# A node-and-edge layer stack: edge terms issued a group ahead, a block-diagonal first product of the gates, and count blocks in rounds of four cells

### What does this kernel compute?

```python
def rel(x):      # layer 0
    h2 = relu(x @ weight1[r] + bias1) @ weight2[r]             # for each relation r
    return relu(segment_sum(h2[src, rel_type] * norm, dst) + bias2)
def attention(x): # layer 1, e = edge_weight1
    a = softmax of e over the edges of one dst
    return elu(segment_sum(x[src] * a, dst))
def propagate(x): # layer 2, twice, with self loops
    return segment_sum(dinv[row] * dinv[col] * x[col], row)
def gated(h):     # layer 3
    gate = silu(edge_attr @ W1.T + b1) @ W2.T + b2             # 40 -> 48 -> 48, every edge
    gate = gate + sum(emb[z[src]] * (emb[z[dst]] @ adaptW.T))  # the edge terms
    msg = gate * h[dst] * (cw * mj)
    x = h + segment_sum(msg, src) / clip(segment_sum(mj, src))
    return layernorm(x) * gamma + beta
```

### What does the change do?

It has three parts. In the first stage the edge terms of group g+1 are made right behind the sums of group g, ahead of the cell counts and rank pieces; VectorE makes the one-hot tiles of group g+1 behind the edge terms of g; and the one-hots of the cell counts have three slots for two. In the gates, the two 40-row products of a quad become one of 104 rows with a block-diagonal weight (its rows between are zeroed once), followed by one Silu over 112 rows for two over 48; the bias `b2` is then taken from one row. The count blocks are gathered and evicted in rounds of four cells for three, in whole PSUM banks, and rounds run across the steps of nine cells. Some saved sums move to another place so that the wider weight has room.

```diff
+HOTS = 3
...
+QUART = 4
 SGROUPS = -(-CELLS // SG)
...
-        c_hot = VQ[:, 2 * TILES:2 * TILES + 2 * GROUP * SLOTS].bitcast(BF16) \
-            .rearrange("p (s k n j) -> p s k n j", s=2, k=2, j=GROUP)
+        c_hot = VQ[:, 2 * TILES:2 * TILES + HOTS * GROUP * SLOTS].bitcast(BF16) \
+            .rearrange("p (s k n j) -> p s k n j", s=HOTS, k=2, j=GROUP)
...
-        ROUNDS = -(-CELLS // TRIO)
+        ROUNDS = -(-CELLS // QUART)
+
+        def counted_by(a):
+
+            return ROUNDS if a == SGROUPS - 1 else (a + 1) * SG // QUART
+
+        def rounds_of(a):
+
+            return range(counted_by(a - 1) if a else 0, counted_by(a)) if 0 <= a < SGROUPS else range(0)
         def count_bank(r):
-            first = REDUCED * SG // TRIO
+            first = -(-REDUCED * SG // QUART)
             return (5, 1)[r % 2] if r < first else 5 if (r - first) % 2 else 4
...
             def blocks_store(a):
-                sp.wait_ge(s_blke, BLKE + min(3 * a + 3, ROUNDS))
+                sp.wait_ge(s_blke, BLKE + -(-min(a * SG + SG, CELLS) // QUART))
                 for d, j0, j1, at in pieces(a):
...
                 ts = tiles_of(k)
                 for j, t in enumerate(ts):
-                    mm = pe.matmul(bank(5, SLOTS, SLOTS), c_hot[:, k % 2, 1, :, j], c_hot[:, k % 2, 0, :, j],
+                    mm = pe.matmul(bank(5, SLOTS, SLOTS), c_hot[:, k % HOTS, 1, :, j], c_hot[:, k % HOTS, 0, :, j],
                                    start=(t == 0), stop=(t == TILES_IN - 1))
...
             def wide_terms(g):
-                def terms(i):
-                    pe.wait_ge(s_ohe, g + 1)
-                    if g >= 1:
-                        pe.wait_ge(s_ejr, g)
-...
+                pe.wait_ge(s_ohe, g + 1)
+                if g >= 1:
+                    pe.wait_ge(s_ejr, g)
+...
+            def sum_fixed(g):
+
                 pe.wait_ge(s_w, 2 * g + 2)
...
             def first_layer(fixed):
                 zero_acc()
+                if fixed:
+                    wide_terms(0)
                 for g in range(GROUPS_IN):
                     if fixed:
-                        sum_fixed(g, wide_terms(g))
+                        sum_fixed(g)
+                        if g + 1 < GROUPS_IN:
+                            wide_terms(g + 1)
                     else:
...
                     pe.wait_ge(s_s, q)
                 at = (q % 2) * QH
-                pe.matmul(bank(4, QH, FEAT), w1T[0:ATTR, :], attr[0:ATTR, c % 2, at:at + QH], start=True, stop=True)
-                pe.matmul(ps[HALF:HALF + FEAT, 4 * BANK:4 * BANK + QH], w1T[HALF:HALF + ATTR, :],
-                          attr[HALF:HALF + ATTR, c % 2, at:at + QH], start=True, stop=True).then_inc(s_sp, 1)
+                if loaded is s_attr:
+                    pe.matmul(bank(4, QH, HALF + FEAT), w1T[:, :], attr[0:HALF + ATTR, c % 2, at:at + QH],
+                              start=True, stop=True).then_inc(s_sp, 1)
+                else:
+                    pe.matmul(bank(4, QH, FEAT), w1T[0:ATTR, 0:FEAT], attr[0:ATTR, c % 2, at:at + QH], start=True, stop=True)
+                    pe.matmul(ps[HALF:HALF + FEAT, 4 * BANK:4 * BANK + QH], w1T[HALF:HALF + ATTR, HALF:HALF + FEAT],
+                              attr[HALF:HALF + ATTR, c % 2, at:at + QH], start=True, stop=True).then_inc(s_sp, 1)
...
                     mm.then_inc(s_nr, 1)
-                def count_cells(r):
-
-                    if not 0 <= r < ROUNDS:
+                def count_cells(a, j0, j1):
+
+                    if not 0 <= a < SGROUPS:
                         return
-                    a, u = divmod(r, SG // TRIO)
-                    pe.wait_ge(s_ohs, a + 1)
-                    pe.wait_ge(s_blke, BLKE + r - 1)
-                    if r == REDUCED * SG // TRIO:
-                        pe.wait_ge(s_rec, QUADS_IN)
-                        pe.matmul(bank(6, SLOTS), zeros_b[:, 0:P], zeros_b[:, 0:SLOTS], start=True, stop=False,
-                                  skip_group_check=True)
-                    for i in range(min(TRIO, CELLS - r * TRIO)):
+                    for j in range(j0, j1):
+                        T = a * SG + j
+                        if T >= CELLS:
+                            continue
+                        r = T // QUART
+                        if j == 0:
+                            pe.wait_ge(s_ohs, a + 1)
+                        if T % QUART == 0:
+                            pe.wait_ge(s_blke, BLKE + r - 1)
+                        if T == REDUCED * SG:
+                            pe.wait_ge(s_rec, QUADS_IN)
+                            pe.matmul(bank(6, SLOTS), zeros_b[:, 0:P], zeros_b[:, 0:SLOTS], start=True, stop=False,
+                                      skip_group_check=True)
                         if a >= REDUCED:
-                            pe.matmul(bank(6, 1, at=cell_dst(r * TRIO + i)), ohK_n[:, a % 2, u * TRIO + i, :], XP1[:, 0, 0, FEAT:EW],
+                            pe.matmul(bank(6, 1, at=cell_dst(T)), ohK_n[:, a % 2, j, :], XP1[:, 0, 0, FEAT:EW],
                                       start=False, stop=False, skip_group_check=True)
-                        mm = pe.matmul(bank(count_bank(r), P, at=i * P), ohS_n[:, a % 3, :, u * TRIO + i], ohK_n[:, a % 2, u * TRIO + i, :],
+                        mm = pe.matmul(bank(count_bank(r), P, at=T % QUART * P), ohS_n[:, a % 3, :, j], ohK_n[:, a % 2, j, :],
                                        start=True, stop=True)
-                    mm.then_inc(s_blk, 1)
+                        if T % QUART == QUART - 1 or T == CELLS - 1:
+                            mm.then_inc(s_blk, 1)
                 hidden(0, s_attr)
                 for q in range(PLACES):
                     for n in steps_at(q):
                         if n < SGROUPS:
                             attend_take(n)
-                        count_cells(3 * (n - 3))
-                        count_cells(3 * (n - 3) + 1)
+                        count_cells(n - 3, 0, 6)
                     if q + 1 < QUADS_IN:
                         hidden(q + 1, s_attr)
                     if q < QUADS_IN:
                         gate(q)
                     for n in steps_at(q):
-                        count_cells(3 * (n - 3) + 2)
+                        count_cells(n - 3, 6, SG)
                         if 0 <= n - 3 < SGROUPS:
...
                 if q >= 2:
                     act.wait_ge(s_gp, q - 1)
-                act.activation(sT[0:FEAT, q % 2, :], bank(4, QH, FEAT), ACT.Silu, bias=b1c[0:FEAT, 0:1])
-                act.activation(sT[HALF:HALF + FEAT, q % 2, :], ps[HALF:HALF + FEAT, 4 * BANK:4 * BANK + QH], ACT.Silu,
-                               bias=b1c[HALF:HALF + FEAT, 0:1]).then_inc(s_s, 1)
+                if near:
+                    act.activation(sT[0:HALF + FEAT, q % 2, :], bank(4, QH, HALF + FEAT), ACT.Silu,
+                                   bias=b1c[:, 0:1]).then_inc(s_s, 1)
+                else:
+                    act.activation(sT[0:FEAT, q % 2, :], bank(4, QH, FEAT), ACT.Silu, bias=b1c[0:FEAT, 0:1])
+                    act.activation(sT[HALF:HALF + FEAT, q % 2, :], ps[HALF:HALF + FEAT, 4 * BANK:4 * BANK + QH], ACT.Silu,
+                                   bias=b1c[HALF:HALF + FEAT, 0:1]).then_inc(s_s, 1)
                 if near and q == 0:
...
                 def blocks_out(r):
-                    if not 0 <= r < ROUNDS:
-                        return
-                    a, u = divmod(r, SG // TRIO)
-                    w = min(TRIO, CELLS - r * TRIO) * P
+                    t0, t1 = r * QUART, min(r * QUART + QUART, CELLS)
+                    a0, a1 = t0 // SG, (t1 - 1) // SG
                     act.wait_ge(s_blk, r + 1)
-                    if u == 0 and a >= STORES:
-                        act.wait_ge(s_blkw[a % STORES], stored(a - STORES))
-                    act.activation(blk_slots[a % STORES][:, u * TRIO * P:u * TRIO * P + w], bank(count_bank(r), w), ACT.Copy).then_inc(s_blke, 1)
+                    for a in range(a0, a1 + 1):
+                        if a * SG >= t0 and a >= STORES:
+                            act.wait_ge(s_blkw[a % STORES], stored(a - STORES))
+                    cuts = [t0, a1 * SG, t1] if a1 > a0 and a1 % 3 == 0 else [t0, t1]
+                    for u0, u1 in zip(cuts, cuts[1:]):
+                        slot = u0 // SG % STORES
+                        at = (slot % 3 * SG + u0 % SG) * P
+                        ins = act.activation(blk_areas[slot // 3][:, at:at + (u1 - u0) * P],
+                                             bank(count_bank(r), (u1 - u0) * P, at=(u0 - t0) * P), ACT.Copy)
+                    ins.then_inc(s_blke, 1)
                 def attend_step(n):
                     for m in range(2) if n == 0 else []:
                         distance(m)
                         turn(m)
-                    blocks_out(3 * (n - 3))
+                    rs = rounds_of(n - 3)
+                    for r in rs[0:1]:
+                        blocks_out(r)
```

(62 more changed lines are left out.)

### What did one profiled run look like?

How to read it: one execution, slowest core, us unless ns; L and a number is a source line. 1 busy time by engine, 2 the same in 40 slices (tenths; PEclk the granted TensorE clock), 3 DMA queues, 4 the chain that set the end, 5 groups by cost and what they waited for, 6 DMA issues and landing times.

```text
span 6438.4 us, 114267 instructions
## 1 busy us (share of the span) xinstructions
PE 3787.7 (59%) x42464; PEld 2924.3 (45%) x42467; DVE 4236.0 (66%) x7618; ACT 2630.9 (41%) x5527; POOL 4026.2 (63%) x4023
## 2 busy tenths in 40 slices
PE   8244444545545545436656666666666666898885
PEld 7144444322222222214444444444444445887775
DVE  5554544666666666716666666666666667888999
ACT  2111111111111111224555555555555555788886
POOL 3766666666666666675555565566566665436996
PEclk7555555555555555555565555556665567999998
DMA  4545422222222222123333333333333333687775
GB/s 163 177 157 168 123 49 46 49 55 49 51 48 50 51 47 48 41 37 57 62 58 61 62 60 61 60 62 63 61 65 63 61 61 71 191 230 197 212 212 141
DMA packets 1135477, 575.83 MB, mean 89 GB/s; under 512 B 752611, under 2 KB 1074543, under 8 KB 1134785
## 3 DMA queue, kind: packets, MB, share of 16 engines
q1 hardware_dynamic: 1030017, 457.40, 29.9%
q0 software_dynamic: 104896, 110.96, 7.9%
HBM read 399.84 MB, written 168.16 MB: 88 GB/s over the span
## 4 chain that ended last, share of the span: by engine, by line
another core or an unknown queue 23%; DVE 18%; PE 18%; issue 15%; ACT 12%; POOL 10%; SPq 3%; DMA 1%; DVEq 0%; ACTq 0%; POOLq 0%
PE ps L1653 3%; ACT rb L1805 3%; DVE ps L2340 3%; PE ps L1425 3%; POOL meta_b L1203 2%; POOL meta_b L1200 2%; PE ps L1367 2%; ACT meta_a L1735 2%; PE ps L1467 2%; ACT at_table L1850 2%; ACT rb L1850 2%; POOL ring L1065 1%; PE ps L1477 1%; DVE meta_a L2430 1%
## 5 line engine op out<-in xcount | busy, mean ns | idle before, releaser
L1077 POOL DMA_INDIRECT by_src<-meta_a,row_src x1612 | 1637.6, 1016 | 1080.6 <-issue 451.6
L1065 POOL DMA_INDIRECT ring<-h_table,meta_b x1616 | 1650.9, 1022 | 878.4 <-issue 447.9
L1720 ACT ACTIVATE ring<-ring,meta_b 128x48 f32<-128x48 f32 x1616 | 386.4, 322 | 2114.0 <-DMA ring<-h_table,meta_b 2053.7
L1425 PE MATMUL ps<-ring,WX 128*128 128x48 bf16 x2188 | 421.9, 236 | 722.0 <-DVE row_src L2504 520.7
L1467 PE MATMUL ps<-meta_a,w1T 40*48 40x256 f32 x806 | 397.0, 587 | 533.0 <-DMA meta_a<-in_attrT 210.9
L1425 PEld LDWEIGHTS ps<-ring,WX 128*128 128x128 bf16 x2188 | 363.6, 166 | 748.8 <-DVE row_src L2504 543.6
L2870 DVE TENSOR_TENSOR meta_b<-big,ps 128x1152 bf16<-128x1152 bf16 (+1 forms) x546 | 699.0, 1280 | 0.0
L1607 PE MATMUL ps<-dst_i,meta_b 128*128 128x128 bf16 x2450 | 367.8, 292 | 434.2 <-ACT rb L1850 169.8
L1559 PE MATMUL ps<-WX,meta_b 128*128 128x49 bf16 (+1 forms) x14742 | 585.2, 199 | 41.9 <-issue 38.0
L1559 PEld LDWEIGHTS ps<-WX,meta_b 128*128 128x128 fp8e4 (+1 forms) x14742 | 568.5, 107 | 43.8 <-issue 39.3
L1425 PE MATMUL ps<-row_src,WX 128*128 128x48 bf16 x4376 | 453.3, 233 | 147.7 <-issue 147.4
(11 more groups left out here) (396 smaller groups left out, 9493.1 us busy)
## 6 DMA issues: line engine op xcount, KB each, us to landing
by_src<-default SPq DMA_DIRECT2D x44, 1456.0 KB
meta_a<-by_src SPq DMA_DIRECT2D x229, 234.0 KB, 3.9
rb<-lo_rows SPq DMA_DIRECT2D x202, 256.0 KB
rb<-src_rows SPq DMA_DIRECT2D x273, 144.0 KB
rb<-dst_rows SPq DMA_DIRECT2D x273, 144.0 KB
meta_a<-in_attrT SPq DMA_DIRECT2D x402, 80.0 KB
ring<-h_table,meta_b POOLq DMA_INDIRECT x1616
by_src<-meta_a,row_src POOLq DMA_INDIRECT x1612
```

The costliest lines, as they stand in the source:

```text
L1065: pool.indirect_dma_start(ring[:, gg % RING, j, 0:width], None, table, bass.IndirectOffsetOnAxis(ap=index(g * GROUP + j), axis=0)) \
L1077: pool.indirect_dma_start(by_src, bass.IndirectOffsetOnAxis(ap=row_src[:, t:t + 1], axis=0), rec[:, q % RECS, j, :], None).then_inc(s_sc[q ...
L1425: mm = pe.matmul(acc_of(FROM[T] + h, FEAT), hot_w[:, g % 2, h, :, j], rows, start=False, stop=False, skip_group_check=True)
L1720: scaled = act.activation(row, row, ACT.Copy, scale=meta_b[:, t, M_NORM:M_NORM + 1])
```

### What were the times without the change?

| | |
|---|---|
| time, median of 3 | 6414.0 us (6410.6 to 6421.62) |
| profiled execution, time and span | 6440.29 us, 6438.4 us |
| busy: PE, PEld, DVE | 59%, 45%, 66% |
| busy: ACT, POOL | 41%, 63% |

### What did the forecast say?

No engine was taken as full in the first two stages: GpSimd waits for VectorE, VectorE for TensorE; in the gates GpSimd waits. Terms -50 + 50 - 115 took 6414 to about 6300 us, range 6200 to 6395 (8 in 10).

### Faster or slower?

Slower: a run takes 3.0% more time than it did.

The changed kernel takes 6,617.0 us (median of 8, 6,600.9 to 6,630.7) against 6,423.0 us of the kernel before in the same comparison (6,401.9 to 6,431.1): ratio 1.0305, 95% interval 1.0287 to 1.0323. It is slower by 3%. The profiled execution's span went from 6,438.4 to 6,609.2 us, up by 170.8 us.

The account below looks back on a forecast made before the run.

Parts of the forecast that it names:

- term for the gates: Gates stage: ScalarE loses one Silu a quad and 204 of 817 evictions, cutting GpSimd's wait; -115 us.
- While cell counts run, early edge terms and a third slot win 50 us.: First stages, 70 groups with cell counts: most of VectorE's waits go, 100 us, half of it counted; -50 us.
- While rank pieces run, the edge terms stand ahead of them and cost 50 us.: First stages, 113 groups with rank pieces: VectorE waits longer, 1.0 us a group at worst, about half seen; +50 us.
- the first two steps: First two stages: -50 us while cell counts run and +50 us while rank pieces run.
- The last stage stays.: Last stage, after the gates: no change in time claimed.
- The strongest way to the other side: Gates win only 20 us, edge terms ahead of rank pieces cost 113 us, first part nothing: about 6505 us; slower: 0.09.

### Why was the prediction wrong?

The prediction was 6,300 us, faster; the kernel became slower by 3%. The main cause is a wait that the sum didn't have at all. With rounds of four cells over groups of nine, the last cells of three groups in four lie in a round that is filled and evicted a step later. SyncE waits for that eviction before it stores the group, and the gates' attribute loads stand behind the store in its order. TensorE's first product then waited 620.4 us for these loads instead of 210.9, GpSimd's scatters 623.5 us for the gate instead of 368.5, and the scatters' stretch grew from 2,688.6 to 2,924.3 us. With the store alone moved one step later the changed kernel took 0.9877 of the time before; with the loads alone moved to ScalarE, and SyncE held as long as ever, 0.9877 as well; with the same kind of wait put into the kernel before, and nothing else, that one took 1.076 of its time. Rounds of four against rounds of three, with the rest of the kernel equal and the store in place, cost about 290 us (1.0402 against 0.9951 of the time before, both with two products and two Silus).

The diff showed it: the store's condition became the round that holds the group's last cell, rounded up, and in SyncE's loop the attribute load of the next two quads comes behind that store. The prediction read the evictions as work of ScalarE that becomes less, and not who waits for them. So its term for the gates, 115 us less, came out as 235.7 us more in the scatters' stretch.

Point by point:

- *While cell counts run, early edge terms and a third slot win 50 us.* The size was right, the way to it only in part. From the first count product to the last it was 875.8 us before (314.6 to 1,190.4) and 831.0 after (319.7 to 1,150.7), 45 us less; the other kernels with the changed first stage took 822.2 to 825.2 us, and one with the old first stage 864.0. The wait that the third slot was to remove did go: from 400 to 1,200 us VectorE's wait at the count one-hots, 60.1 us for the counts and 148.0 us for "remote", fell to 31.4 us of "remote" and under 2 us for the counts. But its wait at the edge one-hots, which was to shrink too, grew: 37.1 us for the edge terms and 115.7 us for "remote" became 80.2 and 219.7 us. So most of the wait moved to the edge one-hots, and the prediction had counted only the rows with a name, the smaller part of it. GpSimd's wait for the adaptation fell from 85.5 to 5.5 us and moved in part to the sums of TensorE, 37.3 us for 4.6. VectorE's rows in that stretch, before and after, and then GpSimd's after:

```profile
DVE VQ L2305 <- remote: 148.0, 26, 9.6
DVE WX L2398 <- remote: 115.7, 19, 11.1
```
```profile
DVE WX L2435 <- remote: 219.7, 39, 13.9
DVE WX L2435 <- PE ps L1424: 80.2, 16, 6.2
DVE VQ L2342 <- remote: 31.4, 14, 6.9
```
```profile
POOL ring L1077 <- PE ps L1434: 37.3, 12, 5.5
POOL ring L1077 <- DVE meta_a L2474: 5.5, 18, 0.3
```

- *While rank pieces run, the edge terms stand ahead of them and cost 50 us.* The wait came, the cost didn't. From 1,400 to 2,400 us, before and after:

```profile
DVE ps L2340 <- remote: 166.4, 44, 7.4
DVE WX L2398 <- remote: 97.2, 20, 10.4
DVE ps L2340 <- PE ps L1308: 68.7, 26, 7.0
```
```profile
DVE ps L2377 <- PE ps L1320: 215.5, 67, 7.4
DVE ps L2377 <- remote: 89.3, 19, 12.6
```

VectorE waits 215.5 us for the pieces where it was 68.7, but its other waits shrank from 166.4 + 97.2 to 89.3 us. With the idle time put down to issue (3.1 and 16.1 us at the scan) that is 335.4 us before and 320.9 us after. The stretch from the first scan to the last went from 1,391.2 to 1,365.2 us in these two profiles, but the 26 us don't show a gain of the change: with the old first stage and only SyncE's extra wait it took 1,353.8 us, and in the five other kernels with the changed first stage 1,348.6 to 1,370.6 us. The step took a longer wait in one place for lost time, without asking what the same engine then no longer waits for; what the unnamed releasers are, no run shows.

- *Together the first two steps win nothing.* The changed first stage alone, with rounds of three and two products and two Silus, took 0.9951 of the time before, 31 us less.

- *The gates win 115 us, since ScalarE loses a Silu of 0.47 us a quad and a quarter of its evictions; TensorE wins nothing.* Far too large. The new product and the one Silu together win about 47 us (one Silu over 112 rows takes 0.47 us, as one over 48 did). The rounds of four, with the store out of the way, win nothing: 6,276.1 us against 6,274.5 with rounds of three. And not all of the 47 us need be ScalarE's. Of two kernels with rounds of three, the one with the new product and Silu had from 3,500 to 4,200 us a mean granted clock of 0.65, the one with the old form 0.59, both means between TensorE's two levels of 1.2 and 2.4 GHz (0.5 and 1), and TensorE was busy 402.6 us there for 442.3. The gate's product, the same in both, took 372 ns for 410. First the old form, then the new:

```profile
L1494 PE MATMUL ps<-w2T,meta_a 113*128 113x96 f32 x1612 | 429.0, 410 | 65.6 <-issue 44.9
```
```profile
L1494 PE MATMUL ps<-w2T,meta_a 113*128 113x96 f32 x1612 | 368.7, 372 | 73.6 <-DVE meta_a L2668 43.8
```

Product and Silu were only ever undone together, so no run shows which share is ScalarE's and which TensorE's.

- *The last stage stays.* Right: 1,044.5 us for 1,040.4.

- *The strongest way to the other side*, about 6,505 us, had the right direction with the wrong cause: it counted on edge terms ahead of the rank pieces, for which no profile shows a cost.

Without the wait on SyncE the kernel would, by an estimate from the run with the store a step later, have come out at 0.9877 of 6,423 us, 6,344 us, inside the range of 6,200 to 6,395 us. That would have been luck in part: the first stage wins 31 us where the sum had nothing, and the gates 47 us where it had 115.

### What carries over to other kernels?

When a piece of work is cut into units that no longer end where its consumer's units end, list every wait that now rounds up to the next unit, and for each ask what stands behind it in the waiting engine's order: on the engine that issues the loads, a store that waits is a load that comes late. Put a store that may wait behind the loads of the next step, or let another engine issue one of them. And measure such a change in parts: here the early edge terms with the third slot won 31 us (0.0049 of 6,356), the one product with the one Silu about 47 us, and the rounds of four, worth nothing by themselves, cost about 290 us and hid both.

### What was not expected of the hardware?

A wait of SyncE for one more eviction, with no work added, made the kernel before slower by 475 us (1.0760), while with loads on ScalarE SyncE could be held for 1,347.6 us at the store at no cost. So the time for which SyncE is held tells nothing by itself; what counts is which transfer stands behind the wait. And the kernel before took 6,423 us in the first comparison and 6,357 and 6,356 us beside the two sets of runs, which were on two chips, 1% apart, which is as much as the parts of this change are worth: so every ratio is to the kernel before on the same chip. Whether the 1% is the chip's, no run shows. The first stage's win differs too. It is 69.6 us between the two profiles of the first comparison. In the later profiles the last gather starts at 2,588.7 us with the first stage alone changed, and at 2,629.4 in the kernel before with the added store wait, whose first stage is the old one: 40.7 us, nearer to the 31 us by which the whole kernel became shorter.
